# Attention on one core: six products of bf16 parts in one row half of the array per head, and value products ahead of the scores

## The chip, the cores and the metric

One core of a Trainium2 chip runs the whole program, and the metric is the device time of one execution in microseconds (us). Five engines work beside each other: TensorE (PE: matmuls, with its weight loads PEld), VectorE (DVE), ScalarE (ACT), GpSimd (POOL) and SyncE (SP, which issues transfers). They meet through semaphores, and each runs its own list of instructions strictly in the order in which the program wrote them (weight loads may run ahead of matmuls).

## The reference

Four layers run on x of shape (4, 1024, 128): a state space block, a mixture of 16 experts, causal attention with 16 heads of 8 elements, and a mixture of 8 experts. The change touches only the attention:

```
Q, K, V = einsum('bsd,hkd->bhsk', x, W)      # 16 heads, 8 elements each
scores = einsum('bhqd,bhkd->bhqk', Q, K) / sqrt(8);  scores = where(causal, scores, -inf)
probs = softmax(scores);  attn = einsum('bhqk,bhkv->bhqv', probs, V)
out = einsum('bhsv,hdv->bsd', attn, WO)
```

## The kernel before

A stage ahead of the attention writes q and k of each head to memory, each cut into three bf16 parts (high, middle, low), and v as f32 with a column of ones beside its 8 (VW = 9).

`attention` works in 16 units: one batch entry and a group of GH = 4 heads. For each unit, SP loads a stack of q (`qs`) and one of k (`ks`): the 3 x 3 pairs of parts take 72 rows of the 128, zeros follow, and rows 96 to 98 hold the negated row maximum (three bf16 parts) in `qs` against ones in `ks`. One bf16 matmul over 128 rows then gives q.k of one head to nearly f32 precision, less the maximum. There are three slots of `qs`, `ks` and `vs`.

Two streams of work go through PE. For the unit that is due now: 12 steps (half, kt), in which `scores` multiplies 128 keys by up to 512 queries of each of the four heads. The widths are 512, 384, 256, 128 in the first half (steps 0 to 3), 512 four times (4 to 7), and 512, 384, 256, 128 (8 to 11). Eight of these steps lie on the causal diagonal, and there a second matmul of 128 columns (`mask_k` by the identity) adds a large negative number. ACT takes the exponential from PSUM into `prob`, and `values` multiplies it by v, in f32, into `p_o`: the four heads write to four groups of 32 columns of the array (partitions 0, 32, 64, 96 of PSUM) in two passes. `copy_out` on ACT copies p_o to SBUF when a half is complete; the next half's first `values` waits for this copy (`s_ev`). For the unit after it: jobs ("max", ...), which compute scores the other way round (queries on the partitions) into `p_m` so that DVE can reduce them to row maxima (L1748); "rows" jobs, which transpose the maxima, and from where POOL writes them into the rows of `qs`; and "out" jobs, which transpose finished outputs. `due` spreads the jobs over three points of a step by the share of columns that have been worked off.

In a step before the change PE's order is: scores of heads 0 and 1, jobs, scores of heads 2 and 3, jobs, values of the step before, jobs. PSUM has 8 banks: three for `p_m` (one job each), four for `p_s` (two pairs of heads), and one for `p_o`. `scores` of a pair waits for the exponential of the same pair one step earlier:

```
if not isinstance(u, int) or u * NEXP + k >= 2:
    pe.wait_ge(s_exp, u * NEXP + k - 1)
```

PE, DVE and ACT run unit 0 apart, then loops: PE's has four turns of three units, and two units follow behind it.

## Time and profile before

| | us |
|---|---|
| median of 3 runs | 2152.18 (2150.89 to 2152.2) |
| profiled execution, its own time | 2153.44 |
| its span in the trace | 2151.7 |
| PE, DVE, ACT, POOL busy | 1651.7, 1521.8, 1009.6, 546.2 |
| attention, from its first memset to the last transposed output | 1142.9 to 1706.6 |

A row of a timeline gives the start, the duration, engine, line, operation, output and inputs with their sizes; what stands in brackets is idle time before it and who ended it. A matmul's duration includes its way through the array, so that the next one can start earlier than it ends: spacing of starts shows what it costs.

### The profile page before, as it was taken

How to read it: one execution, taken by the hardware profiler on the slowest of the kernel's cores; microseconds unless marked ns; L12 is line 12 of the kernel's file. 1: busy time of each engine (PE TensorE's matmuls, PEld its weight loads, DVE VectorE, ACT ScalarE, POOL GpSimd, SP SyncE). 2: the span in 40 equal slices, each digit the busy share in tenths (PEclk: the TensorE clock that was granted, in tenths of full speed). 3: DMA queues.
4: the chain of work that ended last, by engine and by line, in shares of the span. 5: the costliest groups of instructions: out<-in, count | busy, mean ns of one | idle time of the engine just before them, and what ended most of it. 6: DMA issues, size and time to landing. Idle time of an engine off the chain costs nothing. (4 is left out here: it accounts for less than half of the span.)

```text
span 2151.7 us, 26211 instructions
## 1 busy us (share of the span) xinstructions
PE 1651.7 (77%) x8172; PEld 922.4 (43%) x8267; DVE 1521.8 (71%) x2163; ACT 1009.6 (47%) x1257; POOL 546.2 (25%) x391
## 2 busy tenths in 40 slices
PE   5656777776767229599362999989999867999997
PEld 2222222222224214496131444444444346888886
DVE  4877999999994663375256887877788346776765
ACT  5763323233323002133260565656566535888886
POOL 0224666566660007303703111111111000000000
PEclk9877999999997559799686999999999978999999
DMA  2115231403103001354337122313121003211100
GB/s 93 61 64 203 82 114 52 144 28 128 39 0 130 0 18 52 87 159 96 53 102 138 29 41 38 51 27 51 36 42 27 2 0 130 98 50 49 50 20 39
DMA packets 85461, 141.02 MB, mean 66 GB/s; under 512 B 14953, under 2 KB 52074, under 8 KB 84202
## 3 DMA queue, kind: packets, MB, share of 16 engines
q1 hardware_dynamic: 78194, 130.87, 21.1%
q0 software_dynamic: 7168, 8.80, 2.1%
q8 instruction: 67, 1.10, 0.2%
q14 instruction: 32, 0.26, 0.0%
HBM read 105.02 MB, written 34.21 MB: 65 GB/s over the span
## 5 line engine op out<-in xcount | busy, mean ns | idle before, releaser
L1748 DVE TENSOR_REDUCE attn_mx<-attn_p_m 128x1 f32<-128x512 f32 (+3 forms) x608 | 372.3, 658 | 94.0 <-PE attn_p_m L1598 62.1
L1689 ACT ACTIVATE attn_prob<-attn_p_s 128x1024 f32<-128x1024 f32 (+3 forms) x384 | 302.0, 812 | 256.1 <-PE attn_p_s L1615 192.9
L450 PE MATMUL scan_p_y<-scan_hc,main_ident 128*128 128x512 f32 x512 | 264.5, 641 | 114.0 <-POOL scan_hc L590 102.2
L590 POOL TENSOR_TENSOR scan_hc<-scan_h,scan_c_bc 128x1024 f32<-128x1024 f32 x128 | 304.8, 2383 | 164.6 <-DVE scan_h L550 164.6
L512 ACT ACTIVATE scan_decay<-mamba_delta,scan_a_neg 128x1024 f32 (+1 forms) x128 | 147.0, 1149 | 314.1 <-DVE scan_h L550 314.1
L550 DVE TENSOR_TENSOR_SCAN scan_h<-scan_decay,scan_p_b 128x1024 f32<-128x1024 f32 x128 | 290.9, 2276 | 0.0
L1595 PE MATMUL attn_p_m<-attn_ks,attn_qs 128*128 128x512 bf16 (+3 forms) x720 | 211.6, 331 | 42.3 <-DMA attn_vs<-v_scratch 34.8
L2115 DVE TENSOR_TENSOR experts_gl<-experts_g,experts_gh 128x1024 fp32r<-128x1024 f32 x128 | 156.5, 1223 | 102.7 <-ACT experts_gh L2093 102.6
L1612 PE MATMUL attn_p_s<-attn_qs,attn_ks 128*128 128x512 bf16 (+3 forms) x738 | 195.5, 326 | 23.0 <-DMA attn_qs<-attn_mt 10.6
L450 PEld LDWEIGHTS scan_p_y<-scan_hc,main_ident 128*128 128x128 f32 x512 | 92.4, 198 | 240.6 <-POOL scan_hc L590 157.7
L2089 ACT ACTIVATE experts_g<-experts_p_h,later_b 128x1024 f32<-128x1024 f32 x128 | 143.4, 1120 | 70.7 <-PE experts_p_h L2061 70.7
L542 DVE TENSOR_TENSOR scan_p_b<-mamba_du,scan_p_b 128x1024 f32<-128x1024 f32 x128 | 154.5, 1211 | 16.0 <-PE scan_p_b L469 15.9
L1779 POOL DMA_DIRECT2D attn_qs<-attn_mt x96 | 46.3, 489 | 454.6 <-DVE attn_mx L1748 383.9
L1625 PE MATMUL attn_p_o<-attn_prob,attn_vs 128*9 128x512 f32 (+3 forms) x1536 | 160.3, 489 | 0.1
L1595 PEld LDWEIGHTS attn_p_m<-attn_ks,attn_qs 128*128 128x128 bf16 x768 | 76.1, 99 | 179.2 <-DVE attn_mx L1748 115.2
L2093 ACT ACTIVATE experts_gh<-experts_g 128x1024 fp32r<-128x1024 f32 x128 | 136.0, 1062 | 4.0
L1612 PEld LDWEIGHTS attn_p_s<-attn_qs,attn_ks 128*128 128x128 bf16 x768 | 72.3, 98 | 103.4 <-ACT attn_prob L1689 37.9
L1313 POOL DMA_INDIRECT slots_scratch<-moe_rows,moe_put x64 | 62.3, 973 | 177.1 <-issue 177.1
L1598 PE MATMUL attn_p_m<-later_mask_q,later_ident_bf 128*128 128x128 bf16 x512 | 100.6, 224 | 4.0 <-issue 2.5
L1615 PE MATMUL attn_p_s<-later_mask_k,later_ident_bf 128*128 128x128 bf16 x512 | 102.0, 220 | 1.2 <-ACT attn_prob L1689 0.2
L1319 POOL DMA_INDIRECT experts_mine<-y_scratch,moe_get x64 | 60.9, 952 | 135.6 <-DMA y_scratch<-experts_yr 116.4
L469 PE MATMUL scan_p_b<-mamba_bc_split,mamba_sel 128*128 (+1 forms) x240 | 76.8, 402 | 16.9 <-PEq L55 8.6
(284 smaller groups left out, 2800.8 us busy)
## 6 DMA issues: line engine op xcount, KB each, us to landing
scan_c_bc<-c_scratch SPq DMA_DIRECT2D x64, 512.0 KB, 3.6
experts_share<-wt_scratch SPq DMA_DIRECT2D x32, 512.0 KB, 3.7
attn_qs<-parts_scratch SPq DMA_DIRECT2D x96, 96.0 KB
parts_scratch<-qkv_parts SPq DMA_DIRECT2D x24, 256.0 KB, 3.8
slots_scratch<-router_zeros SPq DMA_DIRECT2D x10, 512.0 KB
experts_xr<-slots_scratch SPq DMA_DIRECT2D x16, 320.0 KB, 3.2
zs_scratch<-prep_zs SPq DMA_DIRECT2D x8, 512.0 KB, 3.1
u_scratch<-prep_u SPq DMA_DIRECT2D x8, 512.0 KB, 3.5
```

The costliest lines, as they stand in the source:

```text
L450: mm = pe.matmul(p_y[:, c * CH:(c + 1) * CH], ident[:], hc[:, i % SLOTS, c * CH:(c + 1) * CH], start=(s == 0), stop=(s == STATE - 1))
L512: act.activation(decay[:, i % 2], delta[:, bass.ds(b, 1), blk, :].rearrange("p o t -> p (o t)"), ACT.Exp, scale=a_neg[:, blk, s:s + 1]).th ...
L542: dve.tensor_tensor(p_b[:, i % SLOTS], du[:, bass.ds(b, 1), i // STATE, :].rearrange("p o t -> p (o t)"), p_b[:, i % SLOTS], ALU.mult).the ...
L550: dve.tensor_tensor_scan(h[:, i % SLOTS], decay[:, i % 2], p_b[:, i % SLOTS], 0.0, ALU.mult, ALU.add).then_inc(s_scan, 1)
L590: pool.tensor_tensor(hc[:, i % SLOTS], h[:, i % SLOTS], c_bc[:, s], ALU.mult).then_inc(s_hc, 1)
L1595: mm = pe.matmul(p_m[:, x, n * wd:(n + 1) * wd], qs[s][:, half, h, qt % HALF * P:(qt % HALF + 1) * P], ks[s][:, h, c * CH:c * CH + wd], st ...
L1612: mm = pe.matmul(p_s[:, pair, j, 0:CH - q0], ks[s][:, h, kt * P:(kt + 1) * P], qs[s][:, half, h, q0:CH], start=True, stop=not on_diagonal)
L1625: mm = pe.matmul(p_o[32 * h:32 * h + VW, q0:CH], vs[s][:, kt, h], prob[:, t % 2, h, 0:CH - q0], start=(kt == 0), stop=(kt == (half + 1) * ...
L1689: act.activation(prob[:, t % 2, 2 * pair:2 * pair + 2, 0:CH - q0], p_s[:, pair, :, 0:CH - q0], ACT.Exp, scale=SCALE).then_inc(s_exp, 1)
L1748: dve.tensor_reduce(mx[:, c, heads[0]:heads[0] + n, qt:qt + 1], p_m[:, x, 0:n * wd].rearrange("p (h w) -> p h w", h=n), AX.X, ALU.max).the ...
L2089: act.activation(g[:, t % 2], p_h[:, t % 2], ACT.Gelu_apprx_tanh, bias=b1[:, n % EXP1, m:m + 1]).then_inc(s_g, 1)
L2115: dve.tensor_tensor(gl[:, t % RING], g[:, t % 2], gh[:, t % RING].bitcast(F32), ALU.subtract).then_inc(s_lo, 1)
```

## The change

Three products of parts are dropped: of the nine products of parts, six stay (k0 with q0, q1, q2; k1 with q0, q1; k2 with q0), so that one head needs 48 rows, and 51 with the rows of the maximum. Heads 0 and 2 (of a unit) lie in rows 0 to 63, heads 1 and 3 in rows 64 to 127, and each matmul of scores or maxima works on one half of the rows. The masks are still matmuls over all 128 rows. `p_m` becomes two buffers of two banks (one bank for each side), and one job now covers two heads at once: 20 reductions per unit in place of 38, each up to 1,024 elements wide. `p_s` becomes a ring of three banks, one per head; ACT takes one exponential per head (48 per unit, at most 512 wide) in place of one per pair (24, at most 1,024 wide). The value products lag two steps in place of one, stand first in a step, and `prob` has three buffers. The loads per unit are 25 transfers of 8 to 24 rows in place of 12, and the rows of the maxima 6 in place of 3. The zero fills of the stacks fall away.

```diff
-        p_m = ph.ps("p_m", [P, 3, CH])
-        p_s = ph.ps("p_s", [P, 2, 2, CH])
+        p_m = ph.ps("p_m", [P, 2, SIDES, CH])
+        p_s = ph.ps("p_s", [P, 3, CH])
...
-                        for n, h in enumerate(heads):
-                            mm = pe.matmul(p_m[:, x, n * wd:(n + 1) * wd], qs[s][:, half, h, qt % HALF * P:(qt % HALF + 1) * P],
-                                           ks[s][:, h, c * CH:c * CH + wd], start=True, stop=not diagonal)
-                            if diagonal:
-                                mm = pe.matmul(p_m[:, x, (n + 1) * wd - P:(n + 1) * wd], identb[:], mask_q[:], start=False, stop=True)
+                        for n, hp in enumerate(pairs):
+                            for g in range(SIDES):
+                                rows = slice(g * SIDE, g * SIDE + DATA)
+                                mm = pe.matmul(p_m[:, x, g, n * wd:(n + 1) * wd], qs[s][rows, half, hp, qt % HALF * P:(qt % HALF + 1) * P],
+                                               ks[s][rows, hp, c * CH:c * CH + wd], start=True, stop=not on_diagonal)
+                            if on_diagonal:
+                                for g in range(SIDES):
+                                    mm = pe.matmul(p_m[:, x, g, (n + 1) * wd - P:(n + 1) * wd], identb[:], mask_q[:], start=False, stop=True)
...
-                def scores(u, s, t, pair):
+                def scores(u, s, t, hp):
...
+                    e = GH * t + SIDES * hp
+                    if kt == 0 and hp == 0:
+                        pe.wait_ge(s_mrow[half], u * ROW_LOADS + ROW_LOADS)
+                    if not isinstance(u, int) or u * NEXP + e >= 2:
+                        pe.wait_ge(s_exp, u * NEXP + e - 1)
+                    on_diagonal = t in diagonal
+                    for g in range(SIDES):
+                        rows = slice(g * SIDE, g * SIDE + FULL)
+                        mm = pe.matmul(p_s[:, (e + g) % 3, 0:CH - q0], ks[s][rows, hp, kt * P:(kt + 1) * P],
+                                       qs[s][rows, half, hp, q0:CH], start=True, stop=not on_diagonal)
+                        if not on_diagonal:
+                            mm.then_inc(s_st, 1)
+                    if on_diagonal:
+                        for g in range(SIDES):
+                            pe.matmul(p_s[:, (e + g) % 3, 0:P], identb[:], mask_k[:], start=False, stop=True).then_inc(s_st, 1)
...
                     for t in range(NST):
+                        if t >= 2:
+                            values(u, s, t - 2)
+                        elif not isinstance(u, int) or u:
+                            values(u - 1, (s - 1) % SLOTS, NST - 2 + t)
+                        due(t, 1)
                         scores(u, s, t, 0)
-                        due(t, 1)
+                        due(t, 2)
                         scores(u, s, t, 1)
-                        due(t, 2)
-                        if t:
-                            values(u, s, t - 1)
-                        elif not isinstance(u, int) or u:
-                            values(u - 1, (s - 1) % SLOTS, NST - 1)
                         due(t, 3)
...
-                        if t == half_end[0] + 1:
+                        if t == half_end[0] + 2:
                             copy_out(u, 0)
-                        if t == 0 and (not isinstance(u, int) or u):
+                        if t == 1 and (not isinstance(u, int) or u):
                             copy_out(u - 1, 1)
```

The order of PE in step 1 of a unit (queries 384 wide) and the start of what follows it was this before; L1612 are scores, L1615 their masks, L1583 the "out" transposes, L1595 and L1598 a max job with its mask:

```order
L1612 MATMUL attn_p_s<-attn_qs,attn_ks 128x384
L1615 MATMUL attn_p_s<-later_mask_k,later_ident_bf 128x128
L1612 MATMUL attn_p_s<-attn_qs,attn_ks 128x384
L1615 MATMUL attn_p_s<-later_mask_k,later_ident_bf 128x128
L1573 REGISTER_ALU
L1581 ISA
L1583 MATMUL attn_p_m<-main_ident,attn_ob 128x128 x4
L1573 REGISTER_ALU
L1595 MATMUL attn_p_m<-attn_ks,attn_qs 128x384
L1598 MATMUL attn_p_m<-later_mask_q,later_ident_bf 128x128
L1608 REGISTER_ALU
L1612 MATMUL attn_p_s<-attn_qs,attn_ks 128x384
```

Now it is this, on PE at the same step (L1605 scores, L1611 masks, L1620 values, L1576 "out" transposes):

```order
L1601 REGISTER_ALU
L1605 MATMUL attn_p_s<-attn_qs,attn_ks 128x384 x2
L1611 MATMUL attn_p_s<-later_mask_k,later_ident_bf 128x128 x2
L1601 REGISTER_ALU
L1605 MATMUL attn_p_s<-attn_qs,attn_ks 128x384 x2
L1611 MATMUL attn_p_s<-later_mask_k,later_ident_bf 128x128 x2
L1618 REGISTER_ALU
L1620 MATMUL attn_p_o<-attn_prob,attn_vs 9x512 x4
L1566 REGISTER_ALU
L1574 ISA
L1576 MATMUL attn_p_m<-main_ident,attn_ob 128x128 x4
```

The two pairs of scores stand directly behind each other, with no job between them, and the first value product of the new half (512 wide) follows at once; each pair of half-row matmuls is followed by two masks over all rows.

On ACT, at the start of a unit in its loop, the copy of the finished half (L1680) stood behind the first step's two exponentials (L1689):

```order
L1689 ACTIVATE attn_prob<-attn_p_s 128x1024
L1686 REGISTER_ALU
L1689 ACTIVATE attn_prob<-attn_p_s 128x1024
L1677 ISA
L1679 REGISTER_ALU
L1680 ACTIVATE attn_ob<-attn_p_o 128x512
L1686 REGISTER_ALU
L1689 ACTIVATE attn_prob<-attn_p_s 128x2x384
```

Now it (L1676) stands behind the second step's fourth exponential (L1686):

```order
L1686 ACTIVATE attn_prob<-attn_p_s 128x384
L1683 REGISTER_ALU
L1686 ACTIVATE attn_prob<-attn_p_s 128x384
L1683 REGISTER_ALU
L1686 ACTIVATE attn_prob<-attn_p_s 128x384
L1683 REGISTER_ALU
L1686 ACTIVATE attn_prob<-attn_p_s 128x384
L1673 ISA
L1675 REGISTER_ALU
L1676 ACTIVATE attn_ob<-attn_p_o 128x512
L1683 REGISTER_ALU
L1686 ACTIVATE attn_prob<-attn_p_s 128x256
```

The copy moved one step later on ACT, and the four exponentials of that step lie between the value product that it waits for and the copy.

## Rows read from the trace of the kernel before

**Rows 1.** The page: busy us (share of the span) xinstructions of each engine.

```profile
PE 1651.7 (77%) x8172; PEld 922.4 (43%) x8267; DVE 1521.8 (71%) x2163; ACT 1009.6 (47%) x1257; POOL 546.2 (25%) x391
```

**Rows 2.** Windows: busy us (instructions) of PE, PEld, DVE, ACT, POOL; clock, DMA.

```profile
1142.90:1162.00 19.10, 0.00 (x0) 0.02 (x1) 11.24 (x9) 0.00 (x0) 15.65 (x6) 0.50 0.66 91
1162.00:1185.30 23.30, 16.80 (x79) 6.71 (x82) 21.59 (x43) 0.00 (x0) 1.56 (x3) 0.87 0.78 98
1185.30:1680.70 495.40, 464.46 (x3906) 214.93 (x3978) 393.43 (x841) 296.68 (x389) 66.54 (x103) 0.99 0.22 37
1680.70:1706.60 25.90, 22.54 (x199) 8.30 (x197) 2.31 (x12) 19.69 (x27) 1.44 (x3) 1.00 0.01 1
```

**Rows 3.** Timeline of SP: the first load of a unit, once per unit.

```profile
1285.08 0.30 SPq L1544 DMA_DIRECT2D attn_ks<-parts_scratch  x1
1321.34 0.30 SPq L1544 DMA_DIRECT2D attn_ks<-parts_scratch  x1
1352.62 0.30 SPq L1544 DMA_DIRECT2D attn_ks<-parts_scratch  x1
1385.62 0.30 SPq L1544 DMA_DIRECT2D attn_ks<-parts_scratch  x1
```

**Rows 4.** Timeline of PE in one step, with its value products at both ends.

```profile
1404.74 0.38 PE L1612 MATMUL attn_p_s<-attn_qs,attn_ks 128*128 128x512 bf16 x1
1404.96 0.22 PE L1615 MATMUL attn_p_s<-later_mask_k,later_ident_bf 128*128 128x128 bf16 x1
...
1405.23 0.22 PE L1615 MATMUL attn_p_s<-later_mask_k,later_ident_bf 128*128 128x128 bf16 x1
...
1406.26 0.38 PE L1595 MATMUL attn_p_m<-attn_ks,attn_qs 128*128 128x512 bf16 x1
1406.57 0.62 PE L1625 MATMUL attn_p_o<-attn_prob,attn_vs 128*9 128x512 f32 x4
1407.01 0.61 PE L1625 MATMUL attn_p_o<-attn_prob,attn_vs 128*9 128x512 f32 x4
1407.55 0.39 PE L1595 MATMUL attn_p_m<-attn_ks,attn_qs 128*128 128x512 bf16 x1
```

**Rows 5.** Timeline of PE around f32 transposes over the whole array.

```profile
1386.55 0.22 PE L1615 MATMUL attn_p_s<-later_mask_k,later_ident_bf 128*128 128x128 bf16 x1
1386.60 0.60 PE L1583 MATMUL attn_p_m<-main_ident,attn_ob 128*128 128x128 f32 x4
1387.04 0.33 PE L1595 MATMUL attn_p_m<-attn_ks,attn_qs 128*128 128x384 bf16 x1
```

**Rows 6.** Groups of ACT by shape, 1185.3 to 1680.7: busy us, mean ns, idle before.

```profile
L1689 ACT ACTIVATE attn_prob<-attn_p_s 128x512 f32<-128x512 f32 x60 | 33.8, 597 | 33.0 <-PE attn_p_s L1615 33.0
L1689 ACT ACTIVATE attn_prob<-attn_p_s 128x256 f32<-128x256 f32 x60 | 23.1, 384 | 26.3 <-PE attn_p_s L1615 25.2
L1680 ACT ACTIVATE attn_ob<-attn_p_o 128x512 f32<-128x512 f32 x29 | 17.4, 599 | 0.4 <-PE attn_p_o L1625 0.4
```

**Rows 7.** Timeline pieces of PE and ACT: matmul to exponential, exponential to matmul.

```profile
1402.79 0.38 PE L1612 MATMUL attn_p_s<-attn_qs,attn_ks 128*128 128x512 bf16 x1
...
1403.21 1.02 ACT L1689 ACTIVATE attn_prob<-attn_p_s 128x1024 f32<-128x1024 f32 x1 [0.20 <-PE attn_p_s L1612]
...
1405.56 1.94 ACT L1689 ACTIVATE attn_prob<-attn_p_s 128x1024 f32<-128x1024 f32 x2 [1.33 <-PE attn_p_s L1615]
...
1689.81 1.94 ACT L1689 ACTIVATE attn_prob<-attn_p_s 128x1024 f32<-128x1024 f32 x2 [0.66 <-PE attn_p_s L1612]
...
1690.89 0.60 PE L1612 MATMUL attn_p_s<-attn_qs,attn_ks 128*128 128x512 bf16 x2 [0.43 <-ACT attn_prob L1689]
```

**Rows 8.** Timeline of SP and PE: the first unit's loads and the first matmul.

```profile
1146.84 0.35 SPq L1544 DMA_DIRECT2D attn_ks<-parts_scratch  x1
...
1162.01 0.27 PE L1595 MATMUL attn_p_m<-attn_ks,attn_qs 128*128 128x128 bf16 x1 [34.80 <-DMA attn_vs<-v_scratch]
```

More of the change, by code:

```diff
@@ L1488, in attention @@
         half_end = [t for t, (half, kt) in enumerate(steps) if kt == (half + 1) * HALF - 1]
+        diagonal = [t for t, (half, kt) in enumerate(steps) if kt >= half * HALF]
         def width(qt, c):
@@ L1502, in maxima @@
                 for c in range(half + 1):
-                    n = min(GH, CH // width(qt, c))
-                    out += [("max", half, qt, c, range(h, h + n)) for h in range(0, GH, n)]
+                    n = min(HP, CH // width(qt, c))
+                    out += [("max", half, qt, c, range(h, h + n)) for h in range(0, HP, n)]
             return out
@@ L1511, in attention @@
         early = maxima(0)
-        beside = early[:3] + [("rows", 1)] + early[3:5] + [("out", 1)] + early[5:] + late[:9] + [("rows", 0)] + late[9:13] + [("out", 0)] + late[13:]
+        beside = early[:2] + [("rows", 1)] + early[2:4] + [("out", 1)] + early[4:] + late[:7] + [("rows", 0)] + late[7:11] + [("out", 0)] + late[11:]
         beside_first = [j for j in beside if j != ("out", 1)]
@@ L1522, in bank @@
         def bank(jobs, k):
-            return (k - len(jobs)) % 3
+            return (k - len(jobs)) % 2
         def bank_free(jobs, k, start):
-            return start + (k - 2 if k >= 3 else bank(jobs, k) - 2)
+            return start + (k - 1 if k >= 2 else bank(jobs, k) - 1)
         with ph.block() as block:
@@ L1582, in give @@
                         for t in range(HALF):
-                            mm = pe.transpose(p_m[:, x, t * P:(t + 1) * P], ob[:, half, t * P:(t + 1) * P], ident[:])
+                            mm = pe.transpose(p_m[:, x, 0, t * P:(t + 1) * P], ob[:, half, t * P:(t + 1) * P], ident[:])
                         mm.then_inc(s_job, 1)
                     else:
-                        _, half, qt, c, heads = job
+                        _, half, qt, c, pairs = job
                         if job == before[0]:
@@ L1645, in due @@
                                 spent += width(job[2], job[3]) * len(job[4])
-                            elif job == ("out", 1) and t < 1 or job == ("out", 0) and t < half_end[0] + 3:
+                            elif job == ("out", 1) and t < 2 or job == ("out", 0) and t < half_end[0] + 4:
                                 return
@@ L1670, in _ @@
                     unit(u, u % SLOTS, beside if u < LAST else beside_last, (u + 1) // SLOTS + 1)
+                values(LAST, LAST % SLOTS, NST - 2)
                 values(LAST, LAST % SLOTS, NST - 1)
```

146 lines of the change are left out of this document (64 added, 82 removed).

## The prediction

> **What bounds the kernel now.** The windows come first: they show where attention lies and which engine is full there. After loads of 19.1 us and first maxima of 23.3 us, fifteen units take 495.4 us, with PE busy 464.5, DVE 393.4 and ACT 296.7; the last unit takes 25.9 [rows 2]. That is 33.0 us per unit. SP's first load, once per unit, shows that not all are equal: 36.3, 31.3 and 33.0 us [rows 3]. The long one holds the turn of PE's loop. Its excess over the other two is 4.1 us, once in three units, 1.4 per unit; the rest is 31.6 us. All of the program on PE is 1651.7 us of 2151.7 [rows 1], so attention is a quarter of the time, and the stages outside it do not change.
>
> The timeline of PE in one step shows what such a unit is made of [rows 4]. Starts are 0.22 apart behind a matmul of 512 columns (512/2.4 = 213 ns at the full clock, which the windows grant at 0.99), and 0.05 behind a mask [rows 5]. The value products of a step take 0.98 from their start to that of the next matmul. They are two passes of four matmuls each, and the four of a pass run side by side: the second pass starts 0.44 behind the first, while four matmuls of 512 columns behind each other would need at least 0.85. Two passes of 1,024 clocks are 0.85 to 0.88, so about 0.12 is the way out; and they start 0.31 behind a matmul that occupies 0.21, so 0.10 is the way in. Over twelve steps (4,608 query columns per head, 18,432 with four heads) this gives: scores 7.7, maxima 7.7, 64 masks 3.4, values 7.7, their ways in and out 2.6, eight transposes 0.44 per four [rows 5] and the maxima's two transposes 0.3: 30.3 us; a little over one us of waits makes up the 31.6. PE streams without a hole; that is the bound.
>
> **The change, part by part.** I walk PE's list through one unit of its loop, since every engine waits for it. Four prices are needed.
>
> First, half-row matmuls. No row of before has one. If two halves run beside each other, 512 columns of two heads cost 0.213; if not, 0.426. The four value products that share the array through its columns do run side by side (0.44 per pass for four) [rows 4]. I take the first, with 0.04 for the second half's later start, which lies between nothing and the 0.05 that separates two short matmuls [rows 5].
>
> Second, the change of shape. The ways in and out of the values are 0.10 and 0.12 [rows 4]. It is not f32 that costs them: f32 transposes over the whole array start 0.05 behind a mask [rows 5]. So it is the narrower cut of the array. After the change PE goes between halves and whole array at every mask: 59 such passages per unit in the list, beside 23 of the values (24 before). I take 0.10 for each; the bounds are 0 and 0.17 (a matmul's 0.38 less its 0.21 of columns: what a full emptying could cost [rows 4]). The Trainium skill, TensorEngine Tiling (Array Packing), Key Properties, says that changing the tiling mode, not just the tile, drains the engine, and that different tiles run in parallel. By that rule the passages here cost something and the halves overlap; the trace agrees for column groups, and no row of before shows it for row halves.
>
> Third, the second wait of a step. `p_s` has three banks. The pair of heads 2 and 3 needs the bank of head 2 of three exponentials ago and that of head 0 of this very step. So `scores(t, 1)` waits until `scores(t, 0)` has run and ACT has taken head 0. The links: a matmul of 512 columns until ACT starts, 0.42; one exponential of 512, 0.597 [rows 6]; end of the exponential to the next matmul 0.06 (1689.81 + 1.02 = 1690.83, start 1690.89) [rows 7]. Sum 1.09 with the skew. On a diagonal step it is columns 0.213, skew 0.04, passage 0.10, then 0.27 from the mask to ACT (its own 0.22 and the 0.04 by which ACT followed the matmul above; up to 0.33 is seen, 1405.23 to 1405.56 [rows 4, 7]), 0.597, 0.06: 1.28; with 384, 256 and 128 columns 1.12, 0.96, 0.80 (ACT takes 0.083 us less per 100 columns, from 0.597 and 0.384 [rows 6]). Over twelve steps 4 x 1.09 + 2 x 4.16 = 12.7 us pass between the first and second pair. What PE has of its own to put there is one pair, its masks and a job in only four of the twelve steps (steps 2, 4, 8, 10): 7 us. Before, the pair's buffer had been read a whole step earlier, so nothing stood there.
>
> Fourth, `copy_out`. The first value product of a half needs the copy of the half before. Now that copy stands on ACT behind the four exponentials of step 1 (or 5), and the value product stands on PE right behind the second pair of that step. From that pair's start, T: heads 2 and 3 are taken by T + 1.5, the copy of 0.599 [rows 6] by T + 2.1; PE is there at T + 0.5 to 0.6. This stalls PE 1.5 us twice per unit, 3.0. Before, the copy was on its way while PE did two pairs and jobs. Behind PE's stall stand the out job and all maxima, and DVE waits for those.
>
> The sum per unit: between the pairs 12.7 (and 0.3 where a job makes it longer); second pairs with masks 4.1; value columns 7.7 with ways 2.6; sixteen jobs outside the gaps 8.2 (columns, skew, 32 masks, passages); transposes 0.8; the passages behind second pairs 0.6; `copy_out` 3.0. That is 40.0; walked step by step with the overlaps at their places (4.6, 2.4, 3.5, 1.9, 2.2, 3.1, 3.7, 3.1, 3.5, 3.4, 2.4, 1.9, and 3.0) it is 38.8. I take 38.9. With the turn of the loop 1.4: 40.3 against 33.0, fifteen times: **+109 us**.
>
> The last unit has no jobs beside it; ACT bounds it now (19.7 of 25.9 [rows 2]). Then PE's chain bounds it: 12.7 + 4.1 + 7.7 + 2.6 + 3.0 + 0.9, and a tail of 3: 34, **+8**.
>
> The start: first load issued at 1146.84 in 0.35, first matmul at 1162.01 [rows 8]. Twenty-five issues at 0.35 take 9 us in place of 4 for twelve, but carry 0.93 MB in place of 1.33 (48 rows of two heads twice, against 72 of four), and the next slot's loads start later and compete less: 0 to 4 gained, 3 taken. The first maxima are DVE's (21.6 of 23.3 [rows 2]); 18 fewer instructions save 1. Together **-4**.
>
> At nothing: DVE's 20 wide reductions and one operation fewer per cut. DVE has 393.4/15 = 26.2 us per unit [rows 2] and will have less; in 40 it is never late. Its cover is PE's chain; if that went below 26, DVE would set the time. ACT's 48 exponentials are 0.17 of fixed time each, 24 more at most 4 us on top of 19.8, also covered. The loads (11 us of issue per unit) and the six row writes have most of a unit to land. The dropped fills on POOL wait for nobody.
>
> Total: 109 + 8 - 4 = +113 on the profiled 2153.44: 2266, and the median stands 1.3 below that execution: **2265 us**.
>
> **The rivals.** (a) Passages between halves and whole cost nothing. Then 5.0 us per unit go (jobs 2.8, pairs 1.6, 0.6), 2.3 too many remain: 15 x 2.3 + 5 - 4 = +35, 2188. For it: no row shows this passage. Against: the values' 0.10 and 0.12. Without skew too it is 2160. (b) Dearer: the halves do not overlap (6.2 per unit more, 2360), or a passage costs 0.17 and more (3.5 more, 2320). The Trainium skill, TensorE: Matmul & The Clock Gate, Part 3, has row packing measured at 3.07 times for four tiles, which speaks against the first. (c) Faster: DVE becomes the bound, at 26.2 + 1.4 = 27.6 per unit, 15 x 5.4 = -81, 2072. This needs PE's chain between the pairs to be much shorter than the links in rows 6 and 7, or the order on ACT to let it work ahead; it decides when the 38.9 falls under 31.6. PE's own work without waits is 29.9, with free passages 24.9, so the place is the wait for head 0 and the copy: if they were hidden, this case would hold. Against: both waits follow from the order in the program and from measured durations. (d) No change to speak of, when free passages and smaller waits cancel: 2152.
>
> **How the numbers follow.** Main case 0.54, (a) 0.20, (b) 0.12, (c) 0.09, (d) 0.05. A measurement tells 0.2% (4 us) from no change. Faster 0.09, same 0.05, slower 0.86. The range reaches from (a)'s cheaper side, 2170, to the dearer passage, 2335; (c), (d) and the halves that do not overlap lie outside.
>
> **What would show it.** Right: SP's loads some 38 to 40 us apart; the second pair of scores 1.1 to 1.3 behind the first, released by ACT; ACT's copy just before the wide value product, with PE idle 1.5 twice a unit; DVE's share lower. The starts of two half-row matmuls a few hundredths apart show the overlap, and a mask 0.3 to 0.4 behind them the passage. Wrong: masks 0.22 behind (passage free), second halves 0.2 behind the first (no overlap), PE waiting for DVE at the max jobs, or a clock that falls in the new holes, which would make it dearer.

## The result, and the profile after

The changed kernel takes 2391.2 us (median, 2384.9 to 2403.4) against 2151.5 us of the kernel before: ratio 1.112, 95% interval 1.108 to 1.117. Slower was forecast, but +113 us and not +240; 2391 lies outside the range. Executions of one kernel agree within 1.1% in all that follows, but for experiment 3, where three of four ran at a lower clock and took 2364 to 2385 us, and only the fastest is compared.

The page of the changed kernel: busy us (share) xinstructions, and the granted clock of TensorE in 40 slices of the span, in tenths.

```profile
PE 1785.2 (75%) x8267; PEld 870.5 (36%) x8267; DVE 1504.4 (63%) x1843; ACT 1043.0 (44%) x1641; POOL 555.3 (23%) x468
...
PEclk8879999999965889967567667787776876999999
```

Attention streams fewer columns than before, yet PE is busy for 134 us longer than in [rows 1]. The slices from the twenty-first to the thirty-third, which lie in attention, show why: 6 to 8 tenths of the full clock, where [rows 2] have 0.99. The windows of single units, from one copy of the second half's transposed maxima to the next, show it closer. Columns: us; busy us (instructions) of PE, PEld, DVE, ACT, POOL; clock; DMA share; GB/s. The last row is the last unit.

```profile
1276.80:1324.12 47.32, 39.01 (x266) 11.22 (x266) 25.12 (x38) 21.86 (x51) 5.97 (x12) 0.75 0.08 21
1324.12:1380.41 56.29, 44.62 (x266) 11.60 (x266) 25.21 (x38) 21.85 (x51) 5.97 (x12) 0.60 0.07 19
...
1577.40:1621.55 44.15, 35.44 (x266) 11.09 (x266) 25.02 (x37) 21.89 (x51) 5.97 (x12) 0.85 0.08 23
...
1905.66:1946.00 40.34, 28.88 (x194) 7.41 (x193) 1.31 (x5) 22.51 (x51) 2.99 (x6) 0.70 0.01 1
```

The same 266 matmuls and transposes take 44.2 to 56.3 us, in the main longer where the clock is lower (the longest three also hold a return of PE's loop); no unit has it at 1.00. DVE and ACT do the same work in each (25 and 22 us). Fifteen units take 723.9 us; cut in the same way, those of before take 492.7. That is +231 of the +239 of the two spans; the last unit and its tail add 16, and the first maxima are done almost 8 us earlier. Inside one unit the clock goes up and down:

```profile
1240.00:1244.00 4.00, 3.61 (x40) 1.34 (x40) 3.32 (x8) 2.21 (x8) 0.00 (x0) 1.00 0.33 88
1244.00:1248.00 4.00, 2.85 (x30) 0.97 (x28) 3.52 (x4) 2.65 (x5) 0.00 (x0) 1.00 0.04 14
1248.00:1252.00 4.00, 2.32 (x12) 0.32 (x12) 1.89 (x2) 2.16 (x5) 0.00 (x0) 0.77 0.00 0
1252.00:1256.00 4.00, 3.32 (x23) 0.98 (x23) 1.43 (x2) 1.72 (x4) 0.00 (x0) 0.50 0.00 0
```

It is at 2.4 GHz (1.00) or at 1.2 (0.50), and a unit spends a part of its time at each. The timeline of PE has the four prices of the prediction:

```profile
1598.32 1.90 PE L1620 MATMUL attn_p_o<-attn_prob,attn_vs 128*9 128x512 f32 x8 [1.52 <-ACT attn_ob L1676]
...
1603.37 1.05 PE L1620 MATMUL attn_p_o<-attn_prob,attn_vs 128*9 128x512 f32 x8
...
1604.80 0.38 PE L1605 MATMUL attn_p_s<-attn_qs,attn_ks 51*128 51x512 bf16 x2
1605.94 0.39 PE L1605 MATMUL attn_p_s<-attn_qs,attn_ks 51*128 51x512 bf16 x2 [0.76 <-ACT attn_prob L1686]
...
1608.11 0.39 PE L1605 MATMUL attn_p_s<-attn_qs,attn_ks 51*128 51x512 bf16 x2
1608.43 0.28 PE L1611 MATMUL attn_p_s<-later_mask_k,later_ident_bf 128*128 128x128 bf16 x2
1608.65 0.39 PE L1587 MATMUL attn_p_m<-attn_ks,attn_qs 48*128 48x512 bf16 x2
```

Two half-row matmuls (x2) take the 0.38 us of one in [rows 4]: they run side by side. A mask starts 0.32 behind them, 0.213 of columns and 0.10 of passage. The second pair of scores starts 1.14 behind the first (1.09 forecast). PE waits 1.52 us for the copy (1.5 forecast). But the row of that wait also shows eight value products in 1.90 us; the next eight, at the full clock, take 1.05. The waits of PE in ten units (us in total, times, longest):

```profile
PE attn_p_s L1605 <- ACT attn_prob L1686: 53.1, 90, 0.8
PE attn_p_o L1620 <- ACT attn_ob L1676: 28.8, 20, 1.5
PE attn_p_o L1620 <- issue: 10.8, 3, 3.9
```

The third row is the three returns of PE's loop, 3.3 to 3.9 us each. Nobody else keeps PE waiting for long. What was not in the sum is the clock.

### The profile page after: what moved, and what is told of

It reads as the page before. It is cut to its first block and busy times, and to the rows that moved or that the text cites. A ratio compares the mean times of both kernels' runs of the same rounds, so it can differ in the third digit from the quotient of the medians.

```text
span 2390.7 us, 26840 instructions
## 1 busy us (share of the span) xinstructions
PE 1785.2 (75%) x8267; PEld 870.5 (36%) x8267; DVE 1504.4 (63%) x1843; ACT 1043.0 (44%) x1641; POOL 555.3 (23%) x468
## 5 line engine op out<-in xcount | busy, mean ns | idle before, releaser
L1686 ACT ACTIVATE attn_prob<-attn_p_s 128x512 f32<-128x512 f32 (+3 forms) x768 | 334.7, 488 | 468.9 <-PE attn_p_s L1611 334.5
L1745 DVE TENSOR_REDUCE attn_mx<-attn_p_m 128x2 f32<-128x1024 f32 (+2 forms) x320 | 352.6, 1118 | 265.8 <-PE attn_p_m L1591 190.8
L1776 POOL DMA_DIRECT2D attn_qs<-attn_mt x192 | 95.6, 506 | 740.7 <-DVE attn_mt L1731 737.7
L1620 PE MATMUL attn_p_o<-attn_prob,attn_vs 128*9 128x512 f32 (+3 forms) x1536 | 217.6, 648 | 55.1 <-ACT attn_ob L1676 44.3
L1605 PE MATMUL attn_p_s<-attn_qs,attn_ks 51*128 51x512 bf16 (+3 forms) x768 | 157.2, 406 | 86.6 <-ACT attn_prob L1686 86.5
L1587 PE MATMUL attn_p_m<-attn_ks,attn_qs 48*128 48x512 bf16 (+3 forms) x768 | 160.9, 416 | 37.9 <-DMA attn_vs<-v_scratch 31.0
L1605 PEld LDWEIGHTS attn_p_s<-attn_qs,attn_ks 51*128 51x128 bf16 x768 | 38.7, 97 | 207.0 <-ACT attn_prob L1686 184.3
L1587 PEld LDWEIGHTS attn_p_m<-attn_ks,attn_qs 48*128 48x128 bf16 x768 | 39.2, 98 | 184.3 <-issue 105.3
L2049 PE MATMUL experts_p_h<-experts_xh,experts_wh 128*128 128x512 f32 x256 | 79.9, 393 | 11.0 <-DVE experts_wl L2089 11.0
L1591 PE MATMUL attn_p_m<-later_mask_q,later_ident_bf 128*128 128x128 bf16 x512 | 88.1, 266 | 0.0
```

The lines of the kernel that those rows point to most:

```text
L1587: mm = pe.matmul(p_m[:, x, g, n * wd:(n + 1) * wd], qs[s][rows, half, hp, qt % HALF * P:(qt % HALF + 1) * P], ks[s][rows, hp, c * CH:c * C ...
L1605: mm = pe.matmul(p_s[:, (e + g) % 3, 0:CH - q0], ks[s][rows, hp, kt * P:(kt + 1) * P], qs[s][rows, half, hp, q0:CH], start=True, stop=not ...
L1620: mm = pe.matmul(p_o[32 * h:32 * h + VW, q0:CH], vs[s][:, kt, h], prob[:, t % 3, h, 0:CH - q0], start=(kt == 0), stop=(kt == (half + 1) * ...
L1686: act.activation(prob[:, t % 3, h, 0:CH - q0], p_s[:, e % 3, 0:CH - q0], ACT.Exp, scale=SCALE).then_inc(s_exp, 1)
L1745: dve.tensor_reduce(mx[:, c, :, pairs[0]:pairs[0] + n, qt:qt + 1], p_m[:, x, :, 0:n * wd].rearrange("p g (h w) -> p g h w", h=n), AX.X, AL ...
L2049: mm = pe.matmul(p_h[:, t % 2, cols(x)], a[:, e, m * P:(m + 1) * P], b[:, i % 2, cols(x)], start=(k == 0), stop=(k == 2))
```

## The experiments

Three questions: is the clock the missing term, what brings it down, and what does each part of the change cost without it? In what follows a "unit" is read as in the windows above, and a passage is a change of PE from a row half to another shape of the array, or back.

**1. The waits filled with useless half-row matmuls.**

```diff
+                        if t in (2, half_end[0] + 3):
+                            fill(u, s, t - 1, GH * t, GH * (t - 1) + 2, 5)
...
+                        fill(u, s, t, GH * t + 2, GH * t, 2)
                         scores(u, s, t, 1)
```

> The changed kernel with useless matmuls in the two kinds of hole: two of 512 columns, in the lower row half, ahead of each step's second pair of scores, into a score bank that has been read and is about to be written anew, and five ahead of the scores of steps 2 and 6, where TensorE waits for the copy. The output is unchanged; about 2 x 0.213 us of work is added to each of 12 holes of a unit and 1.07 us to two. Theory of the clock (the 126 us that the prediction missed are a granted clock of 0.59 to 0.85 in the units, and it fell because TensorE stands still twelve times in a unit): with the holes partly filled the clock stays at 0.95 or more, a unit takes 40 to 41 us in place of 49.2, the whole about 2265 us (2240 to 2300). Rival (the waits themselves or something else that I have not seen cost it, the clock is a symptom that costs nothing in the path): added work cannot help; 2391 us or more, up to 2391 + 16 x 7 = 2500 us if it does not fit in the holes.

Measured: 2349.5 us, 1.093 of before [1.090, 1.096]. Added work made the changed kernel 42 us faster. Three units behind each other:

```profile
1565.48:1606.20 40.72, 38.47 (x301) 12.89 (x300) 24.83 (x37) 21.87 (x51) 6.00 (x12) 1.00 0.10 24
1606.20:1654.75 48.55, 43.41 (x300) 13.71 (x300) 24.92 (x37) 21.77 (x51) 5.99 (x12) 0.86 0.08 21
1654.75:1708.90 54.15, 53.77 (x302) 14.69 (x300) 25.11 (x38) 22.02 (x51) 6.01 (x12) 0.66 0.08 19
```

At 1.00 a unit takes 40.7 us, as expected; so time follows the clock, and the rival falls. But the clock did not stay up, and 2349.5 lies far above the expected 2300. In the third row PE is busy for 53.8 of 54.2 us, at 0.66: waits filled with half-row matmuls do not keep it.

**2. The copy ahead of the exponentials** (in the changed kernel).

```diff
+                        if t == half_end[0] + 2:
+                            copy_out(u, 0)
+                        if t == 1 and (not isinstance(u, int) or u):
+                            copy_out(u - 1, 1)
                         for h in range(GH):
...
-                        if t == half_end[0] + 2:
-                            copy_out(u, 0)
-                        if t == 1 and (not isinstance(u, int) or u):
-                            copy_out(u - 1, 1)
```

> The changed kernel with ScalarE's copy of the output bank moved ahead of the four exponentials of the step in which it stands. Prediction's term 4 (copy stall, 1.5 us twice per unit) at full clock: 15 x 3.0 = 45 us less, 2346 us. If the clock follows the holes, some of the clock term comes back as well: 2300 to 2345 us. Rival (the exponentials then come late by the copy's 0.6 us, and the stall only moves to the wait for score banks): 0.6 x 2 x 15 = 18 us given back, 2365 us or more.

Measured: 2261.7 us, 1.054 [1.049, 1.059], below the 2300 to 2345 expected: 130 us for one moved instruction that cost PE 2.9 us of waits in a unit, 43 us in fifteen.

```profile
1270.87:1307.35 36.48, 30.65 (x266) 10.55 (x266) 24.82 (x38) 21.89 (x51) 5.99 (x12) 1.00 0.11 27
1307.35:1352.22 44.87, 39.34 (x266) 11.35 (x266) 25.10 (x38) 21.99 (x51) 5.99 (x12) 0.73 0.09 22
```

The first row is the cleanest reading of the changed layout: 36.5 us at 1.00. With the copy's two waits of 1.44 (28.8 us in 20) that is 39.4, where the prediction had 38.9 ahead of the loop's turn. The mean unit went from 48.3 to 40.5 us, 7.8 for 2.9; the other 4.9 are clock.

**3. The row halves alone, with the order, banks, pair exponentials and lag of before.**

```diff
-                    n = min(GH, CH // width(qt, c))
-                    out += [("max", half, qt, c, range(h, h + n)) for h in range(0, GH, n)]
+                    n = min(HP, CH // width(qt, c))
+                    out += [("max", half, qt, c, heads) for heads in ([(0, 2), (1, 3)] if n == 2 else [(0,), (1,), (2,), (3,)])]
...
+                    for g in range(SIDES):
+                        rows = slice(g * SIDE, g * SIDE + FULL)
+                        mm = pe.matmul(p_s[:, hp, g, 0:CH - q0], ks[s][rows, hp, kt * P:(kt + 1) * P],
```

> The kernel before with only the layout of the change: six products in each row half, two heads at a time, and the loads that go with it; banks (3 for maxima, 2 x 2 for scores), the pair exponentials, the lag of one step and the order scores-then-values stay as before. Theory (the two heads overlap, 0.10 us per passage, and the price of the change lies in the ring of banks and the copy): TensorE works 30 to 33 us of a unit, no wait of 1.1 us per step; if the clock stays, a unit is bound by TensorE plus its waits or by VectorE's 26 us: 31 to 34 us, 2110 to 2190 us. If the clock also falls here although it waits little (theory: it is the half-filled array or the share of busy time that brings the clock down, not the waits), 2200 to 2330 us. Rival (the layout itself is what costs): 2391 us.

Measured: 2307.4 us in the fastest execution, which is the profiled one; it lies where the case of a clock that falls although PE waits little had it (2200 to 2330). Two of its units:

```profile
1284.30:1332.20 47.90, 47.82 (x268) 14.15 (x267) 27.68 (x57) 20.33 (x27) 5.98 (x12) 0.68 0.08 21
...
1559.97:1596.78 36.81, 36.23 (x268) 13.16 (x267) 27.06 (x57) 20.20 (x27) 5.97 (x12) 1.00 0.11 27
```

This one decides against the waits as the only cause: in the first row PE is busy for 47.82 of 47.90 us and the clock is 0.68. The Trainium skill, TensorE: Matmul & The Clock Gate, Part 1, says that a block in hardware sets the clock by how busy PE has been. The measurement limits that: a row that counts as busy here holds passages and a half-used array, and it did not keep the clock. The full-clock unit is longer than expected (36.8, not 31 to 34), since my edit gives one head per job of maxima: there its diagonal heads do not overlap, and the program's order has 110 passages between row halves and whole array in a unit, against 72 in the changed kernel.

**4. The order alone, on the whole array.**

```diff
+                        if t >= 2:
+                            values(u, s, t - 2)
+                        elif not isinstance(u, int) or u:
+                            values(u - 1, (s - 1) % SLOTS, NST - 2 + t)
+                        due(t, 1)
                         scores(u, s, t, 0)
-                        due(t, 1)
+                        due(t, 2)
                         scores(u, s, t, 1)
-                        due(t, 2)
-                        if t:
-                            values(u, s, t - 1)
```

> The kernel before with only the order of the change: value products of step t-2 first, then the scores, three probability buffers, copies one step later; whole array, same banks, pair exponentials. Theory (the copy behind the exponentials stalls TensorE 1.5 us twice per unit, the pair ring of banks is as long as before): 0 to 3.0 us per unit, 2152 to 2200 us, with the clock at 0.95 or above. Rival (the order itself brings the clock and the waits): 2300 us or more. Third: a looser lag hides a wait that was there, 2130 us.

Measured: 2216.9 us, 1.031 [1.028, 1.033]. A unit, and one of its two waits:

```profile
1219.78:1256.11 36.33, 31.40 (x263) 14.05 (x266) 25.88 (x58) 19.38 (x27) 4.66 (x7) 1.00 0.25 39
```

```profile
1223.36 1.04 PE L1625 MATMUL attn_p_o<-attn_prob,attn_vs 128*9 128x512 f32 x8 [1.73 <-ACT attn_ob L1681]
```

PE is idle 4.9 us in a unit, about as much as with the early copy (5.8), and the clock is 1.00. Waits of this size alone do not bring it down. The price, 3.5 us of waits for the copy in this unit, is above my 3.0, and 2216.9 above the expected 2200: nothing holds PE between its pairs here, so when the second pair starts (1221.03) ACT still has both pair exponentials to take (from 1221.31) before the copy (1222.70).

**5. Dense stretches, by themselves.** Useless matmuls on PE ahead of the first maxima, without a wait.

```diff
+                run(200, [(whole, CH)])
+                run(200, [(low, CH)])
+                run(400, [(low, CH), (high, CH)])
+                run(200, [(whole, CH)])
+                run(240, [(whole, P), (low, P)])
+                run(200, [(whole, CH)])
+                run(160, [(whole, CH), (low, CH)])
+                run(200, [(whole, CH)])
+                run(480, [(low, CH), (high, CH), (low, CH), (high, CH), (whole, P), (whole, P)])
```

> The changed kernel with dense stretches of useless matmuls on TensorE between the first load and the first maxima, each meant to run without a wait: 200 of 512 columns on the whole array (43 us at the full clock); 200 of 512 in the lower row half alone; 400 of 512, lower and upper half by turns; 200 whole; 240 of 128 columns, whole array and lower half by turns; 200 whole; 160 of 512, whole and lower half by turns; 200 whole; 480 in which four half-row matmuls of 512 are followed by two whole ones of 128. What is read is the granted clock of each and the time of one matmul. Theory D (drains: at each passage the array streams nothing for 0.10 us although its row counts as busy, and the clock falls where too little is streamed): 1.00 in the stretches with one half or both by turns, half the clock in the stretch of 128 columns by turns (0.16 us for 0.053 us of streaming), 1.00 or nearly in 512 by turns (0.31 for 0.213). Theory H (halves: a matmul in a row half counts for less with the clock than a whole one): the clock falls to 0.50 in the stretch of the lower half alone, where there is no passage at all. If both hold, it falls in both. If it stays at 1.00 everywhere, neither, and the waits are all there is.

Windows (us, PE busy and matmuls, clock, DMA share, GB/s): the lower half alone; both halves by turns; 128 columns, whole and lower by turns; the same with 512; four half-row matmuls of 512 and two whole ones of 128 by turns.

```profile
1201.00:1244.00 43.00, 43.00 (x206) 1.00 0.00 0
1244.00:1287.00 43.00, 43.00 (x397) 1.00 0.00 1
...
1331.00:1381.00 50.00, 50.00 (x234) 0.53 0.00 1
1427.00:1477.00 50.00, 50.00 (x157) 1.00 0.00 1
1522.00:1581.00 59.00, 59.00 (x470) 1.00 0.00 1
```

Both halves by turns do twice the matmuls in the same 43 us: a full overlap, 0.108 us each. A half without passages keeps 1.00. Whole and half by turns takes 0.318 us a matmul with 512 columns, 0.10 for each passage, at 1.00; with 128 columns, where the passage is the larger part, it falls to half. The last row has packed halves with matmuls of a mask's size between them, and so passages, but no wait: 1.00. Theory D holds here, H does not show.

**6. Mixed stretches.** For one n, the three patterns have the same columns and passages in time; only the used part of the array differs.

```diff
+                for a, b in ((512, 128), (384, 128), (256, 128), (192, 128)):
+                    for kinds in ([(low, b), (whole, a)], [(low, a), (whole, b)], [(low, a), (high, a), (whole, b)]):
+                        run(60, [(whole, CH)])
+                        run(90, kinds)
```

> As the first kernel of dense stretches, with twelve other patterns, each 90 times, between stretches of 60 whole-array matmuls of 512 columns. For n = 512, 384, 256 and 192 columns: lower half 128 and whole array n; lower half n and whole 128; lower and upper half n side by side and whole 128. The three patterns of one n have the same two passages and the same time of streaming ((n + 128) / 2.4 GHz) in a period; only what of the array works differs. Theory D alone (only drains count): the three patterns of one n have the same clock, and it falls from some n downwards. With halves counted for less (H): at one n or more, the pattern with the whole array for n stays at 1.00 while the lower half alone falls to 0.50, and the two halves side by side go with the whole array.

Three rows for n = 512, three for 384, and the first for 256, in the order of the text:

```profile
1170.00:1213.00 43.00, 43.00 (x181) 1.00 0.02 5
1226.00:1290.00 64.00, 64.00 (x176) 0.53 0.00 0
1306.00:1349.00 43.00, 43.00 (x269) 1.00 0.00 1
1363.00:1400.00 37.00, 37.00 (x174) 1.00 0.00 0
1414.00:1470.00 56.00, 56.00 (x179) 0.53 0.00 0
1487.00:1524.00 37.00, 37.00 (x259) 1.00 0.00 1
1538.00:1584.00 46.00, 46.00 (x180) 0.57 0.00 1
```

Each theory holds in part. With passages, n columns on the lower half alone fall to half the clock; the same on the whole array, or on both halves side by side, stay at 1.00. With 256 columns and 192 all six patterns fall to half the clock.

**7. The waits filled with whole-array matmuls**, same places and number as in experiment 1.

```diff
-                        pe.matmul(p_s[:, bank_at % 3], ks[s][0:FULL, 0, 0:P], qs[s][0:FULL, half, 0], start=True, stop=True)
+                        pe.matmul(p_s[:, bank_at % 3], identb[:], ks[s][:, 0, 0:CH], start=True, stop=True)
```

> As the first kernel with filled holes, but the useless matmuls of 512 columns use all 128 rows (identity as weights) in place of 51 rows of the lower half, at the same places and in the same number, with two more passages per step (2 x 0.10 x 12 = 2.4 us a unit at most). Half-row filling left a pattern of three units of 40.7, 48.5 and 54.2 us (clock 1.00, 0.86, 0.66). Theory H: whole-array filling counts for more, the clock stays at 0.97 or more in every unit, a unit takes 41 to 43 us, the whole 2285 to 2320 us. Theory D: the added passages undo it, pattern as before or worse, 2350 us or more.

Measured: 2297.4 us, 1.068 [1.065, 1.072], 52 us less than with half rows. The same three units:

```profile
1527.63:1568.35 40.72, 38.56 (x301) 12.77 (x300) 24.81 (x37) 21.83 (x51) 5.98 (x12) 1.00 0.10 24
1568.35:1613.56 45.21, 39.86 (x300) 13.06 (x300) 24.81 (x37) 21.79 (x51) 5.98 (x12) 0.95 0.09 23
1613.56:1657.33 43.77, 42.38 (x302) 13.29 (x300) 24.91 (x38) 21.99 (x51) 5.98 (x12) 0.90 0.09 23
```

At 1.00 both kernels have 40.7 us; the whole rows keep the clock better (0.95 and 0.90 against 0.86 and 0.66), though not at the 0.97 expected. That agrees with experiment 6, inside the kernel.

**8. Early copy, and whole-array filling of the rest** (the `fill(..., 2)` of experiment 7 ahead of each second pair, in the kernel of experiment 2).

> The changed kernel with the early copy and with two useless whole-array matmuls of 512 columns ahead of the second pair of scores in each step. At full clock a unit of the early copy takes 36.5 us; filling cost 40.7 - 39.2 = 1.5 us with the copy's holes filled too. If the clock is held at 0.97 or above: 37.5 to 38.5 us a unit, 2190 to 2215 us, faster than the early copy alone (2262 us) although TensorE has 5 us more work in a unit. If the clock theory is wrong: 2262 us or more.

Measured: 2247.6 us, 1.046 [1.043, 1.048], 14 us faster than the early copy alone, with 5 us more work in a unit. At 1.00 its units take 37.8 us, as expected; the mean is 39.2 and the time above the expected 2215, so clock remains lost: the size missed.

**9. The masks left out**, in the kernel of experiment 2.

```diff
-                            if on_diagonal:
-                                for g in range(SIDES):
-                                    mm = pe.matmul(p_m[:, x, g, (n + 1) * wd - P:(n + 1) * wd], identb[:], mask_q[:], start=False, stop=True)
...
-                            pe.matmul(p_s[:, (e + g) % 3, 0:P], identb[:], mask_k[:], start=False, stop=True).then_inc(s_st, 1)
```

> The changed kernel with the early copy, and without the masks: the 64 mask matmuls of a unit are left out, so keys behind a query count in the maxima and the sums. Passages fall from some 82 to some 36 per unit. At full clock 64 x 0.053 / 1 (no overlap between two masks) + 46 x 0.10 = 8 us of TensorE's work less; the waits for exponentials take some of it back. Theory D: the clock rises to 0.95 or more in most units and a unit takes 29 to 33 us; the whole 2080 to 2150 us. Theory H: the clock still falls (more half-row work per us than before), 0.75 to 0.9 in the mean, 2150 to 2230 us.

This kernel no longer computes causal attention; only its time is read. Measured: 2225.3 us, 1.035 [1.030, 1.040], in the range of theory H. Passages fell to 28 a unit by the program's order, and the clock went down, not up:

```profile
1447.05:1480.73 33.68, 25.15 (x202) 6.72 (x202) 24.62 (x38) 21.76 (x51) 5.97 (x12) 0.90 0.11 29
...
1518.43:1559.84 41.41, 32.97 (x202) 7.23 (x202) 24.68 (x37) 21.76 (x51) 5.97 (x12) 0.67 0.09 23
```

So it is not the passages as such. With them the masks' own columns went, and PE stands idle for 8.5 us of the first row; which of these brought the clock down this run does not separate. Theory D in the form that I had given it is wrong.

**10. Row halves, grouped**: as 3, with both heads of a job side by side and masks gathered.

```diff
                             if job[0] == "max":
...
+                                later_masks = give_max(u, (s + 1) % SLOTS, jobs, given, start, loads)
+                                if held:
+                                    held()
+                                    held = None
+                                if later_masks:
+                                    later_masks()
```

> The row halves of the change with the banks, the pair exponentials, the lag of one step and the order of the kernel before (as the layout-only kernel), and with the matmuls of TensorE grouped: a job of maxima gives both heads of a pair side by side and then all its masks, and where scores and the job behind them are both on the diagonal, both pairs of half-row matmuls go first and the masks of both after. Passages between half and whole array: 60 per unit by the program's order, against 72 in the changed kernel and 110 in the layout-only kernel. TensorE's work at full clock: 30.65 us (the changed kernel with the early copy) less 12 x 0.10, 29.5 us; VectorE 27.1 us. If the clock holds, a unit takes 30 to 32 us against 32.9 of before: 2100 to 2140 us. Theory D (the drains bring the clock down): fewer drains and denser streaming, so the clock stays higher than the layout-only kernel's 0.82, but some falls remain, as streaming is still broken up: 2120 to 2220 us. Rival (with rows in halves the clock falls whatever the order): the clock as in the layout-only kernel, 2250 us or more.

Measured: 2190.6 us, 1.019 [1.016, 1.022], the best kernel with row halves, and in the range that theory D gave.

```profile
1257.75:1291.02 33.27, 29.36 (x266) 10.21 (x266) 26.38 (x57) 19.93 (x27) 5.97 (x12) 1.00 0.11 30
...
1328.59:1367.88 39.29, 36.36 (x274) 11.21 (x266) 26.47 (x58) 20.31 (x27) 5.97 (x12) 0.77 0.09 25
```

At 1.00 a unit takes 33.3 us, 29.4 of them busy; 3.9 are waits, 3.6 of these for VectorE's reductions. That is no less than before's 33.0 [rows 2]. The overlap is paid back in passages and in waits for the two banks that a job now needs at once.

**11 and 12. Passages put into the kernel before, and the same time as columns.** At 36 places of a unit, among the scores:

```diff
                         on_diagonal = kt * P >= half * CH
+                        if pair or j:
+                            pe.matmul(p_s[:, pair, j, 0:64], ks[s][0:51, h, 0:P], qs[s][0:51, half, h, 0:64], start=True, stop=True)
```

```diff
+                            pe.matmul(p_s[:, pair, j, 0:CH], ks[s][:, h, 0:P], qs[s][:, half, h, 0:CH], start=True, stop=True)
```

> The kernel before, all on the whole array, with 36 useless matmuls of 64 columns in the lower row half per unit, three in each step among the scores: 72 passages between half and whole array, as many as in the changed kernel. At full clock 36 x (0.027 + 2 x 0.10) = 8.2 us of TensorE's work a unit (32.9 to about 40.5 us, less what waits take), 15 x 7.6 = 114 us: 2265 us with the clock held. Theory D: the clock falls as in the changed kernel, 0.75 to 0.95 in the units, so 2300 to 2400 us. Rival (passages cost their 0.10 us and no more; it is something else of the change that brings the clock down): clock 0.98 or above, 2240 to 2275 us.

> The control to the kernel with added drains: at the same 36 places of a unit one useless matmul of 512 columns on the whole array, which takes 0.213 us where the small one with its two passages takes 0.227. The added time is the same, 36 x 0.213 = 7.7 us a unit, 2260 us with the clock held, but it is streaming and no passage. Theory D: clock 0.98 or above in the units, 2240 to 2275 us, and well below the kernel with drains. Rival (added work of either kind brings the same time): both kernels within 1%.

Measured: with passages 2264.7 us, 1.052 [1.050, 1.055]; with columns 2251.5, 1.047 [1.045, 1.050]. A unit of each:

```profile
1264.79:1304.23 39.44, 39.37 (x304) 16.25 (x302) 27.32 (x57) 20.43 (x28) 4.67 (x7) 1.00 0.20 35
```

```profile
1263.29:1301.94 38.65, 38.58 (x304) 17.75 (x302) 27.32 (x58) 20.44 (x28) 4.67 (x7) 1.00 0.21 36
```

Here the rival was right: 72 passages a unit, in a kernel that otherwise streams, leave twelve of fifteen units at 1.00; the other three, with the returns of the loop in them, have 0.92 to 0.93 (1.00, 0.96 and 1.00 in the control). The two kernels lie 13 us apart, within the 1% of the second rival. The price of one can be read in the timeline of the kernel with passages:

```profile
1265.32 0.22 PE L1617 MATMUL attn_p_s<-later_mask_k,later_ident_bf 128*128 128x128 bf16 x1
1265.47 0.20 PE L1613 MATMUL attn_p_s<-attn_qs,attn_ks 51*128 51x64 bf16 x1
1265.61 0.34 PE L1614 MATMUL attn_p_s<-attn_qs,attn_ks 128*128 128x384 bf16 x1
```

In: 0.15 less the mask's 0.053; out: 0.14 less 0.027: 0.10 and 0.11. Over the unit, (39.37 - 30.8) / 36 = 0.238 per small matmul, 0.106 a passage.

**13. The order of the change with the early copy, on the whole array** (experiment 4 with the edit of experiment 2).

> The kernel before with the order of the change (value products of step t-2 first, three probability buffers) and the output copy ahead of the exponentials of its step. Order alone cost 36.3 us a unit against 32.9, all of it, by the profile, in 3.5 us a unit of waits for the copy. If the copy behind the exponentials is the whole price of the order: 32.8 to 33.4 us a unit, 2140 to 2165 us, no difference from before that matters. If the values-first order has a price of its own: 2175 us or more. If the looser lag also hides the two 1.3 us waits of before: down to 2130 us.

Measured: 2157.4 us, 1.0023 [1.0008, 1.0038]. Its usual unit:

```profile
1250.73:1283.44 32.71, 31.84 (x267) 14.01 (x266) 25.89 (x57) 19.39 (x27) 4.66 (x7) 1.00 0.25 43
```

Value products first cost next to nothing; 60 of the 65 us of experiment 4 were the copy's place on ScalarE.

**Taken together.** The columns that PE streams in a unit come from the prediction's own sum: 27.7 us at the full clock before (scores 7.7, maxima 7.7, masks 3.4, values 7.7, transposes 1.2), 20.0 with halves side by side; what an experiment adds or drops is put in. The passages are counted in the program's order; the 24 of the value products in a whole-array kernel are not among them. "Idle" is a unit at 1.00 less PE's busy time. The means are of the profiled execution, which for experiment 2 lies 21 us above the median.

| kernel | streamed us | passages | idle us | unit at 1.00 | mean of 15 | mean less unit at 1.00, x15 |
|---|---|---|---|---|---|---|
| before | 27.7 | 0 | 0.7 to 2.3 | 31.4 to 33.0 | 32.8 | - |
| 13, order with early copy | 27.7 | 0 | 0.9 | 32.7 | 33.2 | 7 |
| 12, columns added | 35.4 | 0 | 0.1 | 38.7 | 39.1 | 6 |
| 11, passages added | 28.7 | 72 | 0.1 | 39.4 | 40.2 | 11 |
| 4, order alone | 27.7 | 0 | 4.9 | 36.3 | 36.8 | 7 |
| 7, whole-array filling | 27.3 | 72 and more | 2.2 | 40.7 | 42.2 | 21 |
| 8, early copy, filled | 25.1 | 72 and more | 1.6 | 37.8 | 39.2 | 21 |
| 1, half-row filling | 27.3, 7.3 of it on one half | 72 and more | 2.2 | 40.7 | 45.7 | 75 |
| 10, grouped | 20.0 | 60 | 3.9 | 33.3 | 35.3 | 30 |
| 2, early copy | 20.0 | 72 | 5.8 | 36.5 | 40.5 | 60 |
| 3, halves alone | 22.2, 4.3 of it on one half | 110 | 0.6 | 36.8 | 43.1 | 94 |
| 9, masks left out | 16.6 | 28 | 8.5 (at 0.90) | none | 37.5 | - |
| changed kernel | 20.0 | 72 | 8.7 | (39.4) | 48.3 | 133 |

The last column holds what the clock costs and the three returns of the loop with it: some 7 us where the clock hardly falls (experiments 12 and 13), 10.8 in the changed kernel. The 39.4 in brackets is 36.5 with the copy's waits. Streaming 27.7 us or more with either waits or passages costs next to no clock; with both it costs some (experiments 7 and 8). Most is lost with fewer columns and both, or with columns on one half alone and passages. That the three act together through how thinly the array is used is my reading of the table and of experiments 5 and 6. It contradicts no run, but no run of the kernel varies the columns of a unit alone with passages and waits held, so how much of the 133 each is worth stays open.

## Why the prediction was wrong

- Half-row matmuls overlap: right (0.38 for two, 0.108 each in a dense stretch).
- A passage costs 0.10: right (0.10 in the changed kernel, 0.106 in experiment 11).
- The second wait of a step: right to 0.05 (1.14 for 1.09 between the pairs).
- The copy's wait: right (1.52 for 1.5; 2.9 a unit for 3.0). Experiment 13 shows that it is nearly all that the order costs (1.0023 without it).
- The unit of 38.9 us: right **at the full clock** (39.4, worked out from experiment 2). The loop's return, 1.4 a unit in the sum, was 0.7 (10.8 us in fifteen): it comes three times, not once in every three units.
- **What failed is that every term was summed at the full clock**, as granted in [rows 2]. The prediction named "a clock that falls in the new holes" in its last sentence only, with no price and no rival of its own. What the runs showed in its place is a clock of 0.60 to 0.85 in the units: about 122 us over fifteen of them (133 less the returns' 10.8), and 8 more in the last unit (at 0.70; +16 for a forecast +8). With +113, 7 for the unit's 0.5 us, 10 less for the returns and 4 gained at the start beyond the forecast, that is 236 of the 239.
- Its place was named only in part. In this kernel less waiting did give clock back (4.9 us a unit in experiment 2), but holes alone leave it at 1.00 (experiment 4), and it falls with hardly a hole (experiment 3).
- The start: almost 8 us gained by the end of the first maxima, for 4 forecast. DVE, ACT, the loads and the fills were hidden, as said (DVE 24.9 a unit, and no matmul waited for it over 0.2 us).
- Rival (a) needed free passages, and they cost 0.10. Rival (b) gave 2320 and 2360 through dearer passages or no overlap; neither happened. Rival (c) needed PE's chain below 31.6 us; experiment 10, which hides both waits, has 33.3.

The full-clock sum was no use as an upper bound, because the change moved the kernel away from the state in which its durations had been read. A crude estimate was at hand: in [rows 2] the first maxima, with PE busy 16.8 of 23.3 us and an idle stage at 0.50 ahead of them, have a clock of 0.87. The unit of 38.9 us could have been priced there: 15 x 38.9 x (1/0.87 - 1), 87 us more, as a dearer case; the 122 measured are more still.

## What to carry to other kernels

A duration of PE holds for the clock at which it was read: where a change thins out what the array streams, by packing, by passages between shapes of the array or by waits, price the unit again at a lower clock, as a case with a chance of its own. Then a stall costs more than its length (here 7.8 us for 2.9), a copy that a later matmul needs belongs ahead of the work that nobody waits for, and useless whole-array matmuls in a wait can pay. Count the passages before packing row halves: here the overlap saved 7.7 us of columns a unit, and with 58 or 43 more changes of shape than before (experiments 2 and 10, those of the value products counted), at 0.10 each, PE's busy time at the full clock went only from 30.8 to 30.7 or 29.4.

## What the hardware showed beyond that

- A matmul row that counts as busy does not keep the clock: 0.68 with PE busy 47.82 of 47.90 us.
- With passages, which part of the array works matters: 512 columns on one half with 128 on the whole array fell to half the clock, on both halves side by side they ran at 1.00; at the full clock both would take the same time. Without passages one half alone kept 1.00 for 43 us.
- Useless work can be a gain: 42 and 94 us in experiments 1 and 7.
